# A small attention layer on 8 cores: embedding rows by gather, or by a product of the whole table with zeros and ones

## The chip, the cores and the metric

The kernel runs on all 8 cores of one Trainium2 chip, with no traffic between the cores. Each of the 4 sequences of 1024 tokens is shared by 2 cores. The metric is the device time in microseconds of the slowest core.

## The reference

```
pos = j - (last place at or before j that held token 4) + 2        # 1 from the first token 1 on
h   = table[pos]                                # table: 1026 x 256, float32
x   = layernorm(h)
kv  = (x @ w_kv_down) @ w_kv_up ; q = x @ w_q   # 256 -> 128 -> 2048 ; 256 -> 1024, 16 heads of 64
h   = h + softmax(causal(q k^T / 8)) v @ w_out
h   = h + ffn(layernorm(h))                     # ternary weights and a low-rank term, relu squared
```

## The kernel before, in words

Every core needs keys and values of all 1024 places of its sequence, but computes queries and outputs for 512 of them (every second block of 64). Products near float32 precision are made of float16 pairs: a value is split into a high part (written by ScalarE, ACT) and a low part (value minus high part, written by VectorE, DVE), and TensorE (PE) adds three products. Before a weight matrix is split it is scaled by a power of two (`winv`), found from the matrix itself.

The program is three blocks; in each, every engine has its own list of instructions, written out in a fixed order, and no engine starts the next block before all have ended this one. The first block (lines 222 to 530), which I call the opening, is all that the change touches, except for one wait. The second holds the 16 heads of attention, the third the end of attention and the feed-forward part. The first product of the second block is line 1218, on PE.

In the opening, VectorE finds `pos` for the 1024 places (lines 310 to 338: marks of the tokens 4 and 1, a running maximum within 8 rows of 128, the ends carried over through PE). When the indices are there, GpSimd (POOL) gathers the 1024 rows of the table by 8 indirect DMAs of 128 rows (line 267). Meanwhile two weight matrices of 1 MB each come in on the SP queue (lines 226 and 227). VectorE reduces each matrix to its largest magnitude per partition (`weight_top`, line 291); a diagonal and a product with ones share it among the partitions (lines 295, 482, 525), and `weight_scales` (lines 301 to 306) makes the power of two.

The rows go in two groups of 4 tiles of 128 (`g` = 0, 1). For a group, `statistics` (lines 344 to 349) waits for the rows and takes mean and variance, `root` on ScalarE the square root (line 444), `norm_scales` (lines 355 to 361) refines 1/std, both engines write the normalised rows `xn` (lines 366, 426), PE transposes them (line 504), and `x_high` (434) and `x_low` (374) split the transposed rows into `xT`. `latent` (493) multiplies them by `w_kv_down`, and `lat_high` (439) and `lat_low` (379) split the result, `latT`. The opening ends with `lat_low(1)`. `weight_high` (215) and `weight_low` (220) split the weights in between. `keep_clock` (473) issues products whose results nobody reads. The residual rows `resid` are copied from `emb` by two DMAs (line 232) once all rows are in, and then `w_proj` is loaded (234). `resid` is first read in the third block, in `statistics2` (line 1420).

## Time and profile before

| what | us |
|---|---|
| median of 3 runs (lowest, highest) | 232.33 (232.17, 232.45) |
| the profiled execution | 232.8 |
| its span, slowest core (core 3) | 230.7 |
| spans of the 8 cores | 223.4 to 230.7 |
| busy in the span: PE, DVE, ACT, POOL | 185.4, 162.4, 129.0, 107.9 |

The span is the time from the first to the last instruction of one core. What lies outside it (232.8 less 230.7) is start and end of the execution. Busy shares are averages over the three blocks, so the opening has to be read from the timeline.

### The profile page before, as it was taken

The numbers are of one execution on the slowest core, as the hardware profiler recorded it, in microseconds if no ns is written. First come the engines' busy times: TensorE is split into PE (matmuls) and PEld (weight loads), VectorE is DVE, ScalarE is ACT, GpSimd is POOL, SyncE is SP. The second block draws the span as 40 slices with busy tenths as digits, with TensorE's granted clock in tenths as the row PEclk, the third lists the DMA queues.
The fourth block names the chain that finished last, engine by engine and source line by source line (L and its number), as shares of the span: only waits on it lengthen the run. The fifth ranks groups of instructions, "written<-read, shape, count | busy, mean of one in ns | idle before, by whom it ended". The sixth has DMA issues, their size and how long they took to land. (4 is left out here: it accounts for less than half of the span.)

```text
span 230.7 us, 5490 instructions; the slowest of 8 cores (223.4 to 230.7 us)
## 1 busy us (share of the span) xinstructions
PE 185.4 (80%) x2132; PEld 133.2 (58%) x2132; DVE 162.4 (70%) x388; ACT 129.0 (56%) x238; POOL 107.9 (47%) x147
## 2 busy tenths in 40 slices
PE   1023885896979989999999999999886998956872
PEld 1003663431336758667677677788675897745651
DVE  4334879687777898888987878699888415553584
ACT  2000672322765878779778777786596515234680
POOL 5780000400355774666657556666579730022560
PEclk9999998897999999999999999999999799988998
DMA  6799460167668432432343233423000000000011
GB/s 143 225 116 71 88 203 3 28 146 211 126 130 250 97 68 49 107 71 63 78 102 70 64 77 84 91 64 80 0 3 3 0 3 3 0 0 0 3 45 45
DMA packets 13816, 17.36 MB, mean 75 GB/s; under 512 B 3384, under 2 KB 9824, under 8 KB 13664
## 3 DMA queue, kind: packets, MB, share of 16 engines
q1 hardware_dynamic: 12752, 15.82, 28.6%
q0 software_dynamic: 384, 1.05, 5.1%
q8 instruction: 17, 0.28, 0.5%
q10 hardware_dynamic: 656, 0.16, 0.4%
q14 instruction: 7, 0.06, 0.1%
HBM read 6.51 MB, written 0.52 MB: 30 GB/s over the span
## 5 line engine op out<-in xcount | busy, mean ns | idle before, releaser
L789 POOL TENSOR_TENSOR prob_lo<-prob 128x448 f16<-128x448 f32 (+1 forms) x80 | 78.2, 981 | 58.5 <-ACT prob L870 56.4
L870 ACT ACTIVATE prob<-ps,coef 128x448 f32<-128x448 f32 (+1 forms) x80 | 58.6, 737 | 29.3 <-PE ps L1136 28.8
L1188 PE MATMUL ps<-v_hi,prob 128*128 128x65 f16 x320 | 39.0, 196 | 0.0
L1189 PE MATMUL ps<-v_lo,prob 128*128 128x64 f16 x320 | 38.9, 194 | 0.0
L1136 PE MATMUL ps<-q,k 65*128 65x512 f16 (+7 forms) x128 | 35.7, 291 | 0.0
L1133 PE MATMUL ps<-q,k 128*128 128x512 f16 (+7 forms) x128 | 34.8, 290 | 1.2 <-DMA q<-max_row 1.2
L1189 PEld LDWEIGHTS ps<-v_lo,prob 128*128 128x128 bf16 x320 | 29.4, 100 | 7.4
L1188 PEld LDWEIGHTS ps<-v_hi,prob 128*128 128x128 bf16 x320 | 30.8, 99 | 4.3 <-issue 0.9
L1191 PE MATMUL ps<-v_hi,prob_lo 128*128 128x65 f16 x256 | 33.2, 194 | 0.0
L1077 DVE CUSTOM_DVE_ANT_0 masked_scores<-ps,causal_f 128x512 bf16<-128x512 f32 x32 | 22.0, 689 | 10.2 <-PE ps L1155 10.1
L1135 PE MATMUL ps<-tri,ident_h 128*128 128x64 bf16 x128 | 24.7, 193 | 0.0
L1191 PEld LDWEIGHTS ps<-v_hi,prob_lo 128*128 128x128 f16 x256 | 24.2, 98 | 0.0
L1354 POOL TENSOR_TENSOR r_sq<-relu 128x256 f32<-128x256 f32 x16 | 10.1, 636 | 28.0 <-ACT relu L1400 27.8
L1080 DVE TENSOR_REDUCE row_max<-ps 128x1 f32<-128x512 f32 x32 | 21.9, 684 | 1.7 <-PE ps L1155 1.4
L1155 PE MATMUL ps<-k,q 128*128 128x512 f16 (+1 forms) x72 | 22.7, 343 | 0.0
L1218 PE MATMUL ps<-latT,wkvu 128*128 128x512 f16 x48 | 15.1, 378 | 1.2 <-DVE v_lo L961 0.6
L1136 PEld LDWEIGHTS ps<-q,k 65*128 65x128 f16 x128 | 12.5, 98 | 5.5 <-issue 0.2
L1478 DVE TENSOR_TENSOR rT<-r_sq,rT 128x256 f16<-128x256 f32 x16 | 9.1, 590 | 8.7 <-ACT rT L1378 8.7
L473 PE MATMUL ps<-ident,ones 128*128 128x128 f32 x56 | 9.8, 342 | 6.7 <-DMA emb<-L_tok_weights,pos_idx 6.7
L1213 PE MATMUL ps<-xT,wq 128*128 128x512 f16 x48 | 14.1, 408 | 0.9 <-DVE k_pair L957 0.9
L1225 PE MATMUL ps<-wkvu,latT 128*128 128x256 f16 x84 | 13.8, 272 | 1.1 <-DVE k_pair L957 1.1
L1133 PEld LDWEIGHTS ps<-q,k 128*128 128x128 f16 x128 | 12.5, 99 | 2.6 <-issue 2.4
(225 smaller groups left out, 421.5 us busy)
## 6 DMA issues: line engine op xcount, KB each, us to landing
k<-k_pair SPq DMA_DIRECT2D x48, 128.0 KB, 2.4
q<-q_pair SPq DMA_DIRECT2D x48, 64.0 KB, 2.1
wkvu_f<-L_attn_w_kv_up SPq DMA_DIRECT2D x1, 1024.0 KB, 6.4
wq_f<-L_attn_w_q SPq DMA_DIRECT2D x1, 1024.0 KB, 12.0
wpr_f<-L_ffn_w_proj SPq DMA_DIRECT2D x1, 1024.0 KB, 7.2
wfc_f<-L_ffn_w_fc SPq DMA_DIRECT2D x1, 1024.0 KB, 5.9
wo_f<-L_attn_w_out SPq DMA_DIRECT2D x1, 1024.0 KB, 6.5
resid<-emb SPq DMA_DIRECT2D x2, 256.0 KB, 3.7
```

What stands on the lines that cost most here:

```text
L789: pool.tensor_tensor(prob_lo[:, h % 2, span], prob[:, h % 2, span], prob[:, h % 2, :].bitcast(BF16)[:, 2 * span.start + 1:2 * span.stop:2] ...
L870: act.activation(prob[:, h % 2, g_at[g]:g_at[g] + g_width[g]], ps[:, S_BANK + n % 2, 0:g_width[g]], ACT.Exp, bias=coef[:, 3:4], scale=coef ...
L1077: dve.tensor_tensor_reduce(masked_scores[:, :], bank, causal_f[:, :], 1.0, MASKED, ALU.add, ALU.max, best).then_inc(mx_red, 1)
L1080: dve.tensor_reduce(best, bank, AX_X, ALU.max).then_inc(mx_red, 1)
L1133: pe.matmul(dst, k1[:, r, keys], q1[:, r, qs], start=True, stop=False)
L1135: pe.matmul(dst[:, 0:BLK], ident_h[:, :], tri[:, :], start=False, stop=False)
L1136: ins = pe.matmul(dst, k2[0:HD + 1, r, keys], q2[0:HD + 1, r, qs], start=False, stop=True)
L1155: ins = pe.matmul(bank[:, o:o + w], queries[:, P * t:P * (t + 1)], keys[:, key:key + w], start=(m == 0), stop=(not shared))
L1188: pe.matmul(dst, p_hi, v_hi[:, par, kt, a, :], start=(kt == 0), stop=False)
L1189: pe.matmul(dst[:, 0:HD], p_hi, v_lo[:, par, kt, a, :], start=False, stop=False)
L1191: pe.matmul(dst, prob_lo[:, e, o:end], v_hi[:, par, kt, a, :], start=False, stop=False)
L1218: ins = pe.matmul(bank, wkvu[:, wl, P * p:P * (p + 1)], latT[:, xl, BANK * half:BANK * (half + 1)], start=(m == 0), stop=(m == 2))
```

## The change

The rows that attention needs are no longer gathered. The table's rows 1 to 1025 are loaded in order (row `1 + 128 k + p` in partition `p` of tile `k`, and the last row alone in a ninth tile `KT`), and each table row is normalised once. A matrix `pick` of zeros and ones says which table row belongs to which place, and PE multiplies the normalised rows (a float16 pair) by it; that product is already transposed. Since a place never uses a row beyond its own number plus 2, tile `k` is only multiplied into the columns from `128 k - 2` on. The index of the row is found in 2 rows of 1024 instead of 8 of 128. The residual rows are gathered by 4 indirect DMAs, after the weights, and waited for in the third block. The power of two for a weight matrix comes from the root of its sum of squares (ScalarE: `Square` with an accumulator; PE: a product with ones; ScalarE: `Sqrt`) instead of its largest magnitude.

Loads (SP queue):

```diff
-    sp.dma_start(tok_i[:, :], tokens.rearrange("o (t p) -> (o t) p", p=P)).then_inc(tokens_in, 16)
+    sp.dma_start(tok_i[:, :], tokens.broadcast_to([2, T])).then_inc(tokens_in, 16)
+    sp.dma_start(emb[:, 0:4, :], table[1:1 + T // 2, :].rearrange("(k p) c -> p k c", p=P)).then_inc(rows_in[0], 16)
     sp.dma_start(wkvu_f[:, :], w_kvu).then_inc(w_in[KVU], 16)
+    sp.dma_start(emb[:, 4:KT, :], table[1 + T // 2:1 + T, :].rearrange("(k p) c -> p k c", p=P)).then_inc(rows_in[1], 16)
     sp.dma_start(wq_f[:, :, :], w_q.rearrange("(k p) n -> p k n", p=P)).then_inc(w_in[WQ], 16)
-
-    for i in range(KT):
-        sp.wait_ge(rows_in[i], 16)
-    for half in range(2):
-        sp.dma_start(resid[BLK * half:BLK * (half + 1), :, :],
-                     emb[BLK:P, half:KT:2, :]).then_inc(resid_in, 16)
+    sp.wait_ge(w_in[WQ], 16)
     sp.dma_start(wpr_f[:, :, :], w_proj.rearrange("(k p) n -> p k n", p=P)).then_inc(wpr_in, 16)
-    sp.wait_ge(resid_in, 32)
```

GpSimd (ahead of its masks it also gets an `iota` of 2 x 1024, a `tensor_scalar` of 1 x 1024 and two copies of 512 columns; ScalarE's queue gets one DMA of one row, `rows_in[2]`, behind `wkvd_f`):

```diff
-    for i in range(KT):
+    pool.wait_ge(w_in[WQ], 16)
+    for j in range(NQ):
         pool.indirect_dma_start(
-            emb[:, i, :], None, table,
-            bass.IndirectOffsetOnAxis(ap=pos_idx[:, i:i + 1], axis=0)).then_inc(rows_in[i], 16)
+            resid[:, j, :], None, table,
+            bass.IndirectOffsetOnAxis(ap=pos_idx[:, j:j + 1], axis=0)).then_inc(resid_in, 16)
 
```

VectorE: scales, positions, statistics, picks:

```diff
-    def weight_top(m, w):
-        dve.wait_ge(w_in[m], 16)
-        return dve.tensor_reduce(top[:, m:m + 1], w, AX_X if m == KVU else AX_XY, ALU.max,
-                                 apply_absolute_value=True)
-
-    def diagonals(m, count):
-        dve.tensor_tensor(top_diag[:, 0:count, :], ident[:, :].unsqueeze(1).broadcast_to([P, count, P]),
-                          top[:, m:m + count].unsqueeze(2).broadcast_to([P, count, P]),
-                          ALU.mult).then_inc(diag_ready, 1)
-
-    def weight_scales(m, count, bank):
+    def weight_scales(m, count):
         p2, inv = pow2[:, m:m + count], winv[:, m:m + count]
-        then(dve.tensor_reduce(p2, ps[:, bank, 0:count * P].rearrange("p (c n) -> p c n", c=count), AX_X,
-                               ALU.max))
+        dve.wait_ge(norm_out, 1 if m == KVD else 2)
         then(dve.tensor_single_scalar(p2.bitcast(I32), p2.bitcast(I32), EXP_BITS, ALU.bitwise_and))
-        then(dve.tensor_scalar(p2, p2, 2.0 ** -30, None, ALU.max))
+        then(dve.tensor_scalar(p2, p2, 2.0 ** -30 * SQUARE_SHIFT, 1.0 / SQUARE_SHIFT, ALU.max, ALU.mult))
         then(dve.reciprocal(inv, p2))
-        dve.tensor_scalar(inv, inv, W_TOP, None, ALU.mult).then_inc(winv_ready, 1)
-
-    dve.wait_ge(early_set, 5)
+        dve.tensor_scalar(inv, inv, W_NORM, None, ALU.mult).then_inc(winv_ready, 1)
+
...
+    dve.wait_ge(early_set, 8)
+    dve.wait_ge(start_in, 16)
+    dve.tensor_scalar(start_next[:, :], start_b[:, :], 1.0, None, ALU.add).then_inc(first_set, 1)
+    dve.tensor_scalar(first[:, :], start_b[0:2, :], first_a[:, 0:1], first_b[:, 0:1], ALU.mult, ALU.add)
+    then(dve.scalar_tensor_tensor(found[:, :], tok_i[:, :], marks[:, 0:1], place[:, :],
                                   ALU.is_equal, ALU.mult))
+    dve.tensor_tensor_scan(last_found[:, :], found[:, :], found[:, :], first[:, 0:1], ALU.max,
+                           ALU.max).then_inc(found_ready, 1)
...
+    def statistics():
+        for i in range(KT):
+            if i % 4 == 0:
+                dve.wait_ge(rows_in[i // 4], 16)
+            dve.bn_stats(stats[:, i, :], emb[:, i, :])
+        dve.wait_ge(rows_in[2], 16)
+        then(dve.bn_stats(stats[0:1, KT, :], emb[0:1, KT, :]))
+        dve.wait_ge(edge_set, 2)
+        for i in range(KT):
+            dve.bn_aggr(mv[:, i, :], stats[:, i, :])
+        then(dve.bn_aggr(mv[0:1, KT, :], stats[0:1, KT, :]))
+        dve.tensor_scalar(var[:, :], mv[:, :, 1], EPS, None, ALU.add).then_inc(var_ready, 1)
...
+    def rows_low(g):
+        tiles = ROWS_OF[g]
+        dve.wait_ge(rows_hi, g + 1)
+        dve.tensor_tensor(x_rows[:, 1, tiles, :], xn[:, tiles, :], x_rows[:, 0, tiles, :],
+                          ALU.subtract).then_inc(rows_lo, 1)
+
+    def picks(ks):
+        dve.wait_ge(row_of_out, 2)
+        for k in ks:
+            dve.tensor_scalar(pick[:, k, pick_from(k):], row_of[:, pick_from(k):], row_no[:, k:k + 1],
+                              None, ALU.is_equal).then_inc(picked, 1)
```

`row_of` and `pick` are float16, `row_no` is a float32 column. The order on VectorE is now:

```
start_next, first, found, last_found, alive_row, alive_col, statistics, pos_idx (128 x 4),
picks(range(5)), norm_scales (once, 9 tiles), normalised 2, 3, 4, 7 and the last row, rows_low(0) (1280 columns),
weight_scales(KVD, 2), picks(range(5, KT)), pick_last, rows_low(1) (1024 columns),
weight_low(0), x_low(0, 0), x_low(0, 1), weight_low(1), x_low(1, 0), lat_low(0), weight_scales(WQ, 1), lat_v0,
x_low(1, 1), weight_low(2), coefficients, lat_low(1)
```

ScalarE:

```diff
+    def square(m, w, unused):
+        act.wait_ge(w_in[m], 16)
+        act.activation(unused, w, ACT.Square, scale=SQUARE_SHIFT,
+                       accum_out=squares[:, m:m + 1]).then_inc(squared, 1)
+
+    def norm(m, count, n):
+        act.wait_ge(norm_ps, n)
+        act.activation(pow2[:, m:m + count], ps[:, TOP_BANK, m:m + count], ACT.Sqrt).then_inc(norm_out, 1)
```

Its order is now:

```
row_of: Relu of 2 x (128 x 512) from PSUM; square(KVD) 256 columns, square(KVU) 2048; Sqrt of var; norm(KVD);
normalise(0): 2 tiles, then the high part of tiles 0 to 4; normalise(1): 2 tiles, then the high part of tiles 5 to 8;
weight_high(0), x_high(0, 0), x_high(0, 1), weight_high(1), fbT, square(WQ) 2048, x_high(1, 0), lat_high(0),
norm(WQ), fbv_f, weight_high(2), x_high(1, 1), weight_high(3), lat_high(1)
```

PE:

```diff
+    def picked_x(g, k):
+        tiles = range(5 if g == 0 else KT)
+        for xl in range(2):
+            for i in tiles:
+                first_col = max(pick_from(i), BANK * g)
+                ins = pe.matmul(ps[:, KC * g + k, first_col - BANK * g:BANK],
+                                x_rows[:, xl, i, P * k:P * (k + 1)], pick[:, i, first_col:BANK * (g + 1)],
+                                start=(xl == 0 and i == 0), stop=(g == 0 and xl == 1 and i == tiles[-1]))
+            if g:
+                ins = pe.matmul(ps[:, KC * g + k, BANK - 2:BANK], x_rows[0:1, xl, KT, P * k:P * (k + 1)],
+                                pick_last[:, :], start=False, stop=(xl == 1))
```

Its order is now:

```
row_of: 4 products of 512 columns over 2 rows or 1; indices: 8 of one column; sum of squares; keep_clock(10);
picked_x(0, 0), picked_x(0, 1), transpose of fast_b, picked_x(1, 0), latent(0), fbv, sum of squares of w_q,
picked_x(1, 1), latent(1), keep_clock(4)      (before: keep_clock of 9, 5, 5, 5 and 4)
```

Here `pick_from(k)` is `max(128 k - 2, 0)`. `picked_x(0, ...)` waits for `rows_lo` 1 and 5 picks, `picked_x(1, 0)` for `rows_lo` 2 and all picks.

## Rows read from the trace of the kernel before

**Rows 1.** The slowest core: span, and mean clock granted to TensorE.
```profile
core 3: 230.7 us, clock 0.967
```

**Rows 2.** From the page: the chain that ended last, by engine.
```profile
PE 9%; DVE 5%; ACT 1%; issue 1%
```

**Rows 3.** Timeline of core 3: start, duration, engine, line, operation, count [idle before].
```profile
6.37 1.17 POOL L267 DMA_INDIRECT emb<-L_tok_weights,pos_idx  x1 [1.96 <-DVE pos_idx L338]
...
20.85 0.43 DVE L344 BATCH_NORM_STATS2 stats<-emb 128x6 f32<-128x256 f32 x1 [1.22 <-DMA emb<-L_tok_weights,pos_idx]
21.31 0.38 DVE L347 BATCH_NORM_AGGREGATE mv<-stats 128x2 f32<-128x6 f32 x4
21.73 0.17 DVE L349 TENSOR_SCALAR var<-mv 128x4 f32<-128x4 f32 x1
...
22.95 0.17 DVE L355 RECIPROCAL rstd<-std 128x4 f32<-128x4 f32 x1
...
23.95 0.16 DVE L361 SCALAR_TENSOR_TENSOR minus_mean<-mv,rstd 128x4 f32<-128x4 f32 x1
...
42.16 1.46 PE L1218 MATMUL ps<-latT,wkvu 128*128 128x512 f16 x6 [0.30 <-PEq L222]
...
227.82 0.43 DVE L1463 TENSOR_TENSOR res<-res,h 128x256 f32<-128x256 f32 x1
```

**Rows 4.** The same two instructions on core 1, a fast one.
```profile
36.60 1.46 PE L1218 MATMUL ps<-latT,wkvu 128*128 128x512 f16 x6 [1.19 <-PEq L222]
...
220.50 0.43 DVE L1463 TENSOR_TENSOR res<-res,h 128x256 f32<-128x256 f32 x1
```

**Rows 5.** The same on core 4.
```profile
40.18 1.46 PE L1218 MATMUL ps<-latT,wkvu 128*128 128x512 f16 x6 [0.30 <-PEq L222]
...
225.94 0.42 DVE L1463 TENSOR_TENSOR res<-res,h 128x256 f32<-128x256 f32 x1
```

**Rows 6.** Core 4, first 20 us: DMA issues, size, us from issue to landing.
```profile
wq_f<-L_attn_w_q SPq DMA_DIRECT2D x1, 1024.0 KB, 12.4
...
start_b<-start ACTq DMA_DIRECT2D x1, 0.5 KB, 5.0
```

**Rows 7.** Core 3, by line and form: busy us, mean ns of one | idle before.
```profile
L315 DVE TENSOR_TENSOR_SCAN last_found<-found 8x128 f32<-8x128 f32 x2 | 0.8, 450 | 0.0
...
L220 DVE SCALAR_TENSOR_TENSOR wkvu<-wkvu_f,winv,wkvu 128x1024 f16<-128x1024 f32 x2 | 2.6, 1280 | 0.0
...
L374 DVE TENSOR_TENSOR xT<-ps,xT 128x512 f16<-128x512 f32 x4 | 2.6, 684 | 0.7 <-ACT xT L434 0.7
...
L366 DVE TENSOR_SCALAR xn<-emb,mv,rstd 128x256 f32<-128x256 f32 x4 | 1.5, 407 | 0.0
...
L344 DVE BATCH_NORM_STATS2 stats<-emb 128x6 f32<-128x256 f32 x8 | 3.1, 419 | 6.6 <-DMA emb<-L_tok_weights,pos_idx 6.6
...
L325 DVE TENSOR_SCALAR alive_row<-col,start_b 128x128 f32<-128x128 f32 x1 | 0.3, 266 | 0.0
...
L323 DVE TENSOR_SCALAR place_T<-place_T,start_b 128x8 f32<-128x8 f32 x1 | 0.2, 212 | 0.0
...
L215 ACT ACTIVATE wkvu<-wkvu_f,winv 128x1024 f16<-128x1024 f32 x2 | 2.3, 1134 | 0.0
...
L439 ACT ACTIVATE latT<-ps 128x512 f16<-128x512 f32 x2 | 1.2, 586 | 0.5 <-PE ps L493 0.5
```

**Rows 8.** Timeline of PE on core 3: fillers before and after the clock's rise, and `latent`.
```profile
20.87 4.00 PE L473 MATMUL ps<-ident,ones 128*128 128x128 f32 x18 [6.65 <-DMA emb<-L_tok_weights,pos_idx]
...
26.81 1.38 PE L473 MATMUL ps<-ident,ones 128*128 128x128 f32 x10
28.44 1.46 PE L493 MATMUL ps<-xT,wkvd 128*128 128x512 f16 x6 [0.24 <-DVE xT L374]
```

**Rows 9.** Timeline of core 3, third block: two columns on DVE beside a POOL product.
```profile
202.82 1.39 POOL L1354 TENSOR_TENSOR r_sq<-relu 128x256 f32<-128x256 f32 x2 [0.53 <-ACT relu L1400]
...
203.76 0.47 DVE L1438 TENSOR_SCALAR tmp<-tmp 128x2 f32<-128x2 f32 x1
```

More of the change, by code:

```diff
@@ new lines, in norm_scales @@
+                    def norm_scales():
+                        dve.wait_ge(std_ready, 1)
+                        then(dve.reciprocal(rstd[:, :], std[:, :]))
+                        then(dve.tensor_tensor(tmp[:, :], rstd[:, :], rstd[:, :], ALU.mult))
+                        then(dve.tensor_tensor(tmp[:, :], tmp[:, :], var[:, :], ALU.mult))
+                        then(dve.tensor_scalar(tmp[:, :], tmp[:, :], -0.5 * X_SCALE, 1.5 * X_SCALE, ALU.mult, ALU.add))
+                        then(dve.tensor_tensor(rstd[:, :], rstd[:, :], tmp[:, :], ALU.mult))
+                        dve.scalar_tensor_tensor(minus_mean[:, :], mv[:, :, 0], -1.0, rstd[:, :],
+                                                 ALU.mult, ALU.mult).then_inc(rstd_ready, 1)
@@ L386, in coefficients @@
                                                  ALU.mult, ALU.mult)
-                    weight_top(KVD, wkvd_f[:, :, :])
-                    then(weight_top(KVU, wkvu_f[:, :]))
-                    diagonals(KVD, 2)
-                    statistics(0)
-                    dve.wait_ge(top_shared, 1)
-                    weight_scales(KVD, 2, TOP_BANK)
-                    norm_scales(0)
+                    statistics()
+                    dve.wait_ge(idx_ps, 1)
+                    dve.tensor_scalar(pos_idx[:, :], ps[:, IDX_BANK, 0:NQ], 0.0, 1.0, ALU.max,
+                                      ALU.add).then_inc(idx_ready, 1)
@@ new lines, in _ @@
+                    picks(range(5))
+                    norm_scales()
+                    for i in range(2, 5):
+                        ins = normalised(slice(0, P), i)
+                    ins.then_inc(xn_ready2, 1)
+                    normalised(slice(0, P), 7)
+                    normalised(slice(0, 1), KT).then_inc(xn_ready2, 1)
+                    rows_low(0)
+                    weight_scales(KVD, 2)
+                    picks(range(5, KT))
+                    dve.tensor_scalar(pick_last[:, :], row_of[0:1, T - 2:T], 1.0 * T, None, ALU.is_equal).then_inc(picked, 1)
@@ L395, in _ @@
+                    rows_low(1)
                     dve.wait_ge(winv_ready, 1)
                     weight_low(dve, 0)
+                    x_low(0, 0)
+                    x_low(0, 1)
                     weight_low(dve, 1)
-                    x_low(0)
-                    statistics(1)
-                    norm_scales(1)
+                    x_low(1, 0)
                     lat_low(0)
-                    then(weight_top(WQ, wq_f[:, :, :]))
-                    diagonals(WQ, 1)
-                    x_low(1)
```

303 lines of the change are left out of this document (157 added, 146 removed).

## The prediction

> **What bounds the kernel now.** I read the list of cores first. The slowest is core 3, and the time is its time [rows 1]. Then the chain of waits: its shares add up to 16% of the span, so it tells of the last 37 us only and nothing of the opening, where the change is [rows 2]. So I went to the timeline, and there the reader is to look for one instruction, the first product of the second block. It starts at 42.16 on core 3, at 36.60 on core 1 and at 40.18 on core 4 [rows 3 to 5]. From there to the end of the last result (start plus duration) it is 186.1, 184.3 and 186.2 us. The cores thus differ by 5.6 us in the opening and by 1.9 us behind it: the kernel's time is an opening of 42.2 us, 186.1 us of work that the change leaves alone, and 2.45 us after the last result (230.7 less 228.25).
>
> Why core 3 is late in the opening: its gathers are issued from 6.37 us on, but the fourth tile's statistics start at 20.85, after a wait for the DMA, and the variance is there at 21.9 [rows 3]. All else in the opening hangs on that. The rows are the last thing to arrive.
>
> **The change, part by part.** I follow a core like core 4, whose small `start` value lands late (0.7 + 5.0 = 5.7 us) [rows 6].
>
> *Positions.* VectorE now waits for `start` first: two small steps to 5.95, marks over 1024 columns at the price of the 1024-column operation, 1.28, to 7.2, then the scan. Two scans of 128 columns show 0.45 us each; with a fixed part like that of a small operation (0.17, as `var` has it) a column costs 2.2 ns, so 1024 cost 2.4 to 2.6: 9.8 us [rows 3, 7]. The upper bound, 8 x 0.45 = 3.6, would still end at 10.8. GpSimd's new operations run beside this. Four row products of 512 columns on an unwarmed clock and two Relu bring `row_of` to ScalarE by some 12.2 us, then the squares take 0.4 and about 2 us (twice 1.13 less one fixed part) [rows 7]: done at 14.7, ahead of the variance below. Should `Sqrt` need a table of its own loaded, its square roots have until the end of the picks (17 us), so 2 us for that are hidden.
>
> *The table.* Before, the SP queue's 2 MB had landed at 1.6 + 12.4 = 14.0 on core 4, with gathers in between [rows 6]. Now 2 MB end with the second half of the table, without gathers beside them. I take 12.3; the bounds are 10.5 (half a megabyte less at the same start would land that early) and 14.0. The first four statistics are then done. Behind the landing: four statistics at a pitch of 0.33 and one for the last row, 1.75 together; nine aggregates at 0.075 (four took 0.38), 0.75; `var` and steps, 0.25: 2.75 us [rows 3, 7]. Variance at 15.05, which is 6.8 us earlier than on core 3 before. From here on the new kernel does more.
>
> *Picks.* Five comparisons with 1024, 898, 770, 642 and 514 columns, 3848 in all, stand between variance and `norm_scales`. No float16 VectorE operation from SBUF to SBUF is in the rows. The nearest are float32 ones with a pointer scalar: 8 columns 212 ns, 128 columns 266 ns, so 0.45 ns a column, two columns per cycle of a DVE whose ordinary operation needs about 1.04 ns (684 ns at 512 columns) [rows 7]. A two-column `tensor_scalar` also waited until a GpSimd operation had ended (0.47 us instead of 0.17, ending at 204.23, the GpSimd one at 204.21), so this form uses something that both engines share [rows 9]. If two float32 columns go per cycle, half-size elements may go faster still. Bounds: 5 x 0.16 + 3848 x 0.26 ns = 1.8 us at the lower end, twice the float32 rate again, and 0.8 + 3848 x 1.04 ns = 4.8 us at the upper end. I take 1.8, since the rows show the fast form at work, and add 0.4 for a gather's lock on GpSimd, below. With `pos_idx` 0.2 and `norm_scales` 1.2 (22.95 to 24.11) [rows 3], 1/std is there at 15.05 + 0.2 + 1.8 + 0.4 + 1.2 = 18.65. I call this T.
>
> The Trainium skill ("VectorE: DVE Perf Modes", section "The perf-mode tier table") lets `tensor_scalar` take four 16-bit elements a cycle in SBUF and two of float32. The trace agrees on the float32 half, with 0.45 ns a column; the other half no run here shows. By it, an estimate, the picks cost the 1.8 us above; without any such mode 4.8 us.
>
> *From T to the end of the opening*, by a walk over three engines (columns on ACT 0.84 ns + 0.3 us, DVE 1.04 ns + 0.15 us, `latent` six products in 1.46 us [rows 7, 8]):
> - ScalarE writes two tiles (1.1) and the high part of 1280 columns (1.35), VectorE the low part (1.5): T + 4.05. Nothing covers this. The old kernel transposed float32 rows and needed no pair here.
> - `picked_x(0, k)` streams 2 x 1288 columns each, `picked_x(1, k)` 2 x 3336. PE has stood still for some 5 us by then, and fillers after such a pause took 4.00 us for 18 where later ones took 1.38 for 10, that is 2.5 for 18 [rows 8]. So the first two run at about half speed, 4.3 us together: T + 8.4. `picked_x(1, 0)` at full speed 2.95, `latent(0)` 1.4, small ones 0.8, `picked_x(1, 1)` 2.95: T + 16.5. If PE stays warm, 2 us less; if it never warms, 6 more.
> - ScalarE in its gaps must fit `weight_high(1)`, the square of `w_q` (2 us) and two `x_high`; it is at T + 12.8 with `x_high(1, 0)`, before PE asks. It hides under PE's products.
> - Then `x_high(1, 1)` 0.6, `x_low(1, 1)` 0.7, `latent(1)` 1.45, `lat_high(1)` 0.6, `lat_low(1)` 0.7, block end 0.3: T + 21.0. `weight_low(2)` lies beside `latent(1)`.
>
> The opening ends at 18.65 + 21.0 = 39.65 instead of 42.16. The old kernel needed 20.3 us from variance to this point, the new one 24.6: the 6.8 us from the table are mostly spent again.
>
> *At nothing*: `resid`'s four gathers and the single wait (first read in the third block), `w_proj` loaded sooner, the removed maxima and diagonals (replaced by ScalarE's squares, off the path), other shifts of scale.
>
> *Sum.* 39.65 + 186.1 + 2.45 = 228.2 us of span; 2.1 us lie outside it (232.8 less 230.7), and the profiled execution is 0.45 above the median of 232.33: 229.8 us, 2.5 less than before.
>
> **The rivals.**
> - *Picks at one column a cycle*: 3.0 us more, 232.8, within noise of no change or just above it. For it: `xn` with two pointer scalars shows 407 ns at 256 columns, near the 419 of the statistics [rows 7]. Against it: the slope of 0.45 ns and the wait on GpSimd.
> - *GpSimd's lock (slower).* The four new gathers are let go by `pos_idx` and by `w_q`, which lands at about 15 us, just as picks and `normalised` begin, and each keeps GpSimd for 0.95 to 1.17 us [rows 3]. If each holds VectorE's fast form as the product did in [rows 9], it costs up to 4 x 1.05 = 4.2, less the 0.4 counted, 3.8 us: 233.6. It makes the kernel slower once more than 2.9 us of waits lie between the first pick and the last `normalised`. Against it: an indirect DMA is not an arithmetic operation, and the old trace has none beside a fast-form operation. The Trainium skill ("SBUF — State Buffer", section "Who interferes with whom") has a fast-form VectorE operation and a GpSimd one exclude each other for a whole instruction, and the trace agrees for arithmetic.
> - *Better than the sum*: the table's second half lands at 10.5 everywhere (-1.8), and the slowest core is no longer one with 186.1 us behind the opening, but 184.3 (-1.8): 226.2.
> - *It doesn't do what it says*, the rows being not what core 3 waits for: excluded by the 1.2 us waits before each statistic [rows 3].
>
> **How the numbers follow.** Forecast 0.47, better 0.15, one column a cycle 0.15, lock 0.23. A change under 0.2% (0.5 us) can't be told from none by these runs. The forecast's own spread of about 1.5 us leaves a little on the other side: faster 0.43 + 0.15 + 0.04 + 0.03 = 0.65; same 0.02 + 0.05 + 0.02 = 0.09; slower 0.26. Range: from 226.5, just inside the better case, to 233.6, the lock. The forecast's own range is 228.3 to 231.3.
>
> **What would show it right or wrong.** Line 1218's first product on the slowest core at 39 to 40 us, and the cores' openings within 2 us of each other. `var` at 15 us. Each first-group pick at 0.3 to 0.5 us; 1.2 us for the first one is the rival. GpSimd's DMA_INDIRECT between picks of over 0.9 us would be the lock. PE's idle time before `picked_x(0, 0)` ended by `rows_low`, first products at half speed, then PE unbroken to `picked_x(1, 1)`. I am wrong if the table's second half lands after 14 us, if ScalarE or VectorE is what `picked_x(1, 1)` or `latent(1)` waits for longer than 0.5 us, or if the part behind line 1218 changes by over 1.5 us.

## The result, and the profile after

The changed kernel took 235.59 us (median of 10, 234.13 to 239.51) beside 232.22 (230.07 to 242.13) for the kernel before: ratio 1.0162, 95% interval 1.0123 to 1.0201. It is slower by 3.4 us where the forecast had it 2.5 us faster. Where an interval is given here, disturbed executions are left out of it on both sides; medians are over all.

The cores after (answering [rows 1]): span and granted TensorE clock.

```profile
core 0: 229.5 us, clock 0.978
core 5: 233.8 us, clock 0.954
core 6: 233.7 us, clock 0.954
```

The opening on core 5, from the timeline after (start, duration, engine, line, operation, count, idle before and what ended it), answering [rows 3]; rows in between are left out, and the old line 1218 is now 1279:

```profile
10.80 1.39 DVE L357 BATCH_NORM_STATS2 stats<-emb 128x6 f32<-128x256 f32 x4
15.54 1.40 DVE L357 BATCH_NORM_STATS2 stats<-emb 128x6 f32<-128x256 f32 x4 [3.35 <-DMA emb<-L_tok_weights]
18.02 0.17 DVE L364 TENSOR_SCALAR var<-mv 128x9 f32<-128x9 f32 x1
18.18 1.76 DVE L389 TENSOR_SCALAR pick<-row_of,row_no 128x1024 f16<-128x1024 f16 x5
18.99 1.18 POOL L311 DMA_INDIRECT resid<-L_tok_weights,pos_idx  x1 [3.82 <-DVE pos_idx L412]
21.00 1.78 DVE L377 TENSOR_SCALAR xn<-emb,mv,rstd 128x256 f32<-128x256 f32 x5
25.16 4.56 PE L557 MATMUL ps<-pick,x_rows 128*128 128x512 f16 x20 [4.00 <-DVE x_rows L383]
29.77 2.27 PE L557 MATMUL ps<-pick,x_rows 128*128 128x512 f16 x8
32.07 1.58 PE L557 MATMUL ps<-pick,x_rows 128*128 128x512 f16 x8
40.67 1.46 PE L546 MATMUL ps<-xT,wkvd 128*128 128x512 f16 x6 [1.50 <-DVE xT L395]
43.81 1.46 PE L1279 MATMUL ps<-latT,wkvu 128*128 128x512 f16 x6 [0.79 <-PEq L250]
```

VectorE has done the first half and stands 3.35 us until the second half of the table is there at 15.5. The picks are quick. PE waits 4.0 us for `rows_low`, and its first 20 products take 4.56 us. The second block starts at 43.81, where core 3 before had 42.16. From there to the last result it lasts 187.8 us on this core and 185.1 to 189.7 over the cores, where before had 184.1 to 186.2.

Where the second block loses, on the same core (timeline of SP, ScalarE and PE):

```profile
64.39 0.25 ACT L925 ACTIVATE max_row<-ps 4x128 f16<-4x128 f32 x1
66.38 0.58 SPq L804 DMA_DIRECT2D q<-q_pair  x1
67.00 1.90 SPq L805 DMA_DIRECT2D k<-k_pair  x1
68.95 0.65 SPq L809 DMA_DIRECT2D q<-max_row  x1
70.79 0.38 PE L1194 MATMUL ps<-q,k 128*128 128x512 f16 x1 [2.24 <-DMA q<-max_row]
75.71 0.27 ACT L925 ACTIVATE max_row<-ps 4x128 f16<-4x128 f32 x1 [0.81 <-PE ps L1174]
```

ScalarE has written head 1's row of maxima at 64.64. SP issues its DMA only at 68.95: it is busy laying out head 3, and one of these issues takes 1.90 us instead of 0.58. PE waits 2.24 us for the row. Core 3 before issued it at 65.72, 2.9 us after it was written (here 4.3), and PE waited 1.16 us:

```profile
65.72 0.63 SPq L748 DMA_DIRECT2D q<-max_row  x1
67.62 0.38 PE L1133 MATMUL ps<-q,k 128*128 128x512 f16 x1 [1.16 <-DMA q<-max_row]
```

On core 5 after, the clock then falls. The 15 us from 25.0 us into the block on (columns: window, length, busy time and count of PE, PEld, DVE, ACT, POOL, granted clock, DMA share, GB/s):

```profile
68.80:83.80 15.00, 13.01 (x144) 8.19 (x145) 8.61 (x17) 8.20 (x14) 6.89 (x10) 0.89 0.57 145
```

and the same 15 us of the block on core 3 before:

```profile
67.20:82.20 15.00, 14.58 (x183) 9.43 (x184) 11.35 (x22) 10.69 (x18) 8.68 (x12) 1.00 0.59 152
```

The measure for this loss is the interval between two `max_row` activations. From head 1's to head 2's it is 11.3 us here (64.39 to 75.71) and 8.5 on core 3 before (62.55 to 71.02). The later intervals of both kernels agree within 0.2 us, but for a few of the one that is called B below. Behind the last row of maxima the time differs from core to core in both kernels (54.2 to 56.0 us before, 54.6 to 56.4 after); that part is not explained here.

### The profile page after: what moved, and what is told of

Its sections match the earlier page's. It is cut to its first block and busy times, and to the rows that moved or that the text cites. A ratio compares the mean times of both kernels' runs of the same rounds, so it can differ in the third digit from the quotient of the medians.

```text
span 233.8 us, 5542 instructions; the slowest of 8 cores (228.9 to 233.8 us)
## 1 busy us (share of the span) xinstructions
PE 191.9 (82%) x2152; PEld 132.9 (57%) x2152; DVE 163.0 (70%) x380; ACT 138.1 (59%) x250; POOL 113.1 (48%) x153
## 5 line engine op out<-in xcount | busy, mean ns | idle before, releaser
L931 ACT ACTIVATE prob<-ps,coef 128x448 f32<-128x448 f32 (+1 forms) x80 | 58.4, 735 | 30.0 <-PE ps L1197 29.5
L1250 PE MATMUL ps<-v_lo,prob 128*128 128x64 f16 x320 | 38.8, 194 | 0.0
L1249 PE MATMUL ps<-v_hi,prob 128*128 128x65 f16 x320 | 38.8, 195 | 0.0
L1138 DVE CUSTOM_DVE_ANT_0 masked_scores<-ps,causal_f 128x512 bf16<-128x512 f32 x32 | 22.0, 688 | 11.3 <-PE ps L1216 11.3
L1415 POOL TENSOR_TENSOR r_sq<-relu 128x256 f32<-128x256 f32 x16 | 10.1, 635 | 27.4 <-ACT relu L1461 27.1
L1279 PE MATMUL ps<-latT,wkvu 128*128 128x512 f16 x48 | 15.6, 389 | 1.7 <-PEq L250 0.8
L1132 DVE TENSOR_REDUCE row_max<-ps 128x2 f32<-128x512 f32 x16 | 11.0, 690 | 5.7 <-PE ps L1221 5.6
L557 PE MATMUL ps<-pick,x_rows 128*128 128x512 f16 (+4 forms) x52 | 11.6, 384 | 4.0 <-DVE x_rows L383 4.0
## 6 DMA issues: line engine op xcount, KB each, us to landing
wkvu_f<-L_attn_w_kv_up SPq DMA_DIRECT2D x1, 1024.0 KB, 12.4
```

Of the source, the lines that this page charges most:

```text
L931: act.activation(prob[:, h % 2, g_at[g]:g_at[g] + g_width[g]], ps[:, S_BANK + n % 2, 0:g_width[g]], ACT.Exp, bias=coef[:, 3:4], scale=coef ...
L1138: dve.tensor_tensor_reduce(masked_scores[:, :], bank, causal_f[:, :], 1.0, MASKED, ALU.add, ALU.max, best).then_inc(mx_red, 1)
L1249: pe.matmul(dst, p_hi, v_hi[:, par, kt, a, :], start=(kt == 0), stop=False)
L1250: pe.matmul(dst[:, 0:HD], p_hi, v_lo[:, par, kt, a, :], start=False, stop=False)
L1279: ins = pe.matmul(bank, wkvu[:, wl, P * p:P * (p + 1)], latT[:, xl, BANK * half:BANK * (half + 1)], start=(m == 0), stop=(m == 2))
```

## The experiments

Eighteen kernels. All rows of this table are read from the timelines of the 8 cores (us): the variance `var`, the first product of the second block, the block's length to its last result, interval A (head 1's row of maxima to head 2's) and B (head 2's to head 3's). The times are medians. Each ratio is to runs of the kernel before made beside that kernel (medians 231.5 to 232.5), so small differences are better read from the ratios.

| kernel | var | first product | block | A | B | time | ratio to before |
|---|---|---|---|---|---|---|---|
| before | 16.8-21.9 | 36.6-42.2 | 184.1-186.2 | 7.9-8.6 | 8.4 | 232.22 | |
| after | 17.1-18.2 | 41.6-43.8 | 185.1-189.7 | 8.3-13.2 | 8.4-9.2 | 235.59 | 1.0162 |
| e1 | 16.3-19.7 | 41.3-45.2 | 184.0-189.9 | 8.3-11.4 | 8.4-9.5 | 236.52 | 1.0198 |
| e2 | 12.8-16.3 | 39.8-42.5 | 184.7-190.0 | 7.9-11.6 | 8.4-10.0 | 234.28 | 1.0091 |
| e3 | 15.8-20.0 | 39.0-43.2 | 184.3-189.9 | 8.0-11.4 | 8.4-9.6 | 235.61 | 1.0155 |
| e4 | 16.6-22.4 | 33.6-38.8 | 183.9-186.0 | 8.2-8.6 | 8.4 | 228.72 | 0.9859 |
| e5 | 16.0-19.2 | 41.2-44.2 | 185.4-190.3 | 7.4-7.7 | 8.4-10.4 | 237.34 | 1.0226 |
| e6 | 16.3-21.2 | 33.5-38.1 | 185.4-190.5 | 7.4-7.7 | 8.4-10.1 | 230.52 | 0.9938 |
| e7 | 12.6-15.9 | 37.9-41.6 | 185.6-188.8 | 7.7 | 8.4-9.5 | 233.66 | 1.0092 |
| e8 | 14.9-18.2 | 39.0-43.7 | 184.1-187.6 | 8.4-10.9 | 8.4-9.7 | 233.94 | 1.0097 |
| e9 | 14.7-19.0 | 39.0-44.5 | 183.9-187.9 | 8.1-11.1 | 8.4-9.2 | 234.86 | 1.0095 |
| e10 | 16.0-18.5 | 43.4-46.0 | 185.0-189.4 | 8.4-12.8 | 8.4-9.3 | 238.59 | 1.0291 |
| e11 | 16.4-20.7 | 35.0-40.7 | 185.9-189.2 | 9.2-11.4 | 8.4-9.5 | 232.60 | 1.0038 |
| e12 | 16.8-20.6 | 33.7-37.3 | 183.1-185.0 | 7.4-7.7 | 8.4-9.1 | 227.00 | 0.9825 |
| e13 | 16.1-19.6 | 41.7-44.5 | 183.1-186.9 | 7.4-7.7 | 8.4-11.7 | 234.14 | 1.0146 |
| e14 | 13.3-16.1 | 38.8-41.6 | 183.9-188.8 | 7.4-7.7 | 8.4-12.4 | 234.76 | 1.0170 |
| e15 | 16.8-22.0 | 33.6-39.0 | 183.1-187.0 | 7.4-7.7 | 8.4-10.0 | 228.28 | 0.9830 |
| e16 | 15.7-19.7 | 40.9-44.8 | 183.2-187.1 | 7.4-7.7 | 8.4-10.4 | 234.95 | 1.0105 |
| e17 | 17.2-19.3 | 42.1-44.3 | 183.1-185.9 | 7.6-7.7 | 8.4 | 232.81 | 1.0047 |
| e18 | 16.5-21.9 | 34.6-38.7 | 183.2-186.0 | 7.7 | 8.4 | 226.20 | 0.9768 |

**e1: loads out of the way.**

```diff
+ w_fc, u and w_out are loaded in the opening, behind w_proj
- their loads in the second block (lines 815, 816, 820)
```

> The changed kernel, with the loads of w_fc, u and w_out (2 MB) moved from the second block to the opening, behind w_proj. Theory A: in the changed kernel all eight cores enter the second block within 2.2 us of each other (41.6 to 43.8), so their 1 MB loads at its start collide with the heads' small DMAs, PE waits 2 to 3.3 us for the row of maxima around 65 us, its granted clock falls to one half and 2 to 5 us go (behind the first product of the second block 185.1 to 189.7 us, before 184.1 to 186.2). Then here this stretch takes 184 to 186 us on all cores, the waits for the row of maxima fall under 1 us, and the time is 2 to 4 us below the changed kernel (231.5 to 233.5). Rival B: the stretch is longer for a reason that has nothing to do with those loads (other places of the tiles in memory, chance of the clock); then nothing moves: 235 to 236. Rival C: the loads in the opening delay something there: openings later than 43.8.

236.52, ratio 1.0177 to 1.0218: no gain. Interval A is over 11 us on three cores, so the loads alone are not its cause. They come back in e17.

**e2, e3: the opening's two suspects.**

```diff
 e2  the load of the table's second half stands ahead of w_kv_up's
 e3  - keep_clock(10)
     + keep_clock(22)      (ahead of the first picked product)
```

> The changed kernel, with the table's second half loaded ahead of w_kv_up. In the changed kernel the first half, issued first, lands at 10.25 us, w_kv_up at 14.0, the second half at 15.5 and w_q at 18.05, though they are issued within 2 us. Theory A: the queue serves them mostly in order, so the second half lands about 3.5 us earlier (near 12), var comes at 14.5 to 15 instead of 17 to 18 us; w_kv_up lands at 15.5 and its square ends near 17.8, beside the picks. Opening 2.5 to 3 us shorter (39 to 41), time 232.5 to 233.5. Theory B: the four loads share the engines and order hardly counts: second half at 14.5 or later, less than 1 us gained.

> The changed kernel with 22 instead of 10 calls of fillers ahead of the picking products, so that PE's pause of 4.0 us before them falls to about 1 us. Theory A: the first two picking products run at full speed, 2.6 us instead of 4.56, and picked_x(1, 0) 3.2 instead of 3.9; the opening gets 1.5 to 2.6 us shorter, the time 233 to 234. Theory B: ScalarE (w_q's square, then x_high(1, 0)) becomes what PE waits for and less than 0.7 us is left: 235. Theory C: the fillers end late and delay the picking products: openings later than before.

e2 brought some 1.3 us (1.0046 to 1.0135, which overlaps the interval of after a little). On its core 7 all eight statistics run without a break and the variance is there 3.4 us sooner than on core 7 after:

```profile
9.72 2.85 DVE L357 BATCH_NORM_STATS2 stats<-emb 128x6 f32<-128x256 f32 x8 [0.95 <-DMA emb<-L_tok_weights]
13.64 0.17 DVE L364 TENSOR_SCALAR var<-mv 128x9 f32<-128x9 f32 x1
14.72 1.91 ACT L454 ACTIVATE wkvu<-wkvu_f 128x2048 f16<-128x2048 f32 x1 [3.06 <-DMA wkvu_f<-L_attn_w_kv_up]
18.28 0.21 DVE L368 RECIPROCAL rstd<-std 128x9 f32<-128x9 f32 x1 [2.75 <-ACT std L488]
```

The last two lines show where half of that went. ScalarE takes its root only behind the square of w_kv_up, whose load is now the later one, and VectorE stands 2.75 us for it (1.5 to 2.8 us on the eight cores, in after nothing; 1.7 to 2.9 us in e7, which has the same order of loads). So from variance to first product e2 needs 26.0 to 27.4 us, where the changed kernel needs 24.3 to 25.6. A root ahead of that square was not tried.

In e3 variance to first product shrank from about 25 to 23 us, but nothing of that reached the time (1.0131 to 1.0178), with variances up to 20.0 and interval A up to 11.4.

**e4: squares without the table.**

```diff
 before, and: square(KVD), square(KVU), square(WQ), Sqrt on ScalarE
-  weight_top, diagonals and their maxima on VectorE
```

> The kernel before with the second part of the change alone: the powers of two for all three weight matrices from sums of squares on ScalarE, taken while it waits for the gathered rows, instead of maxima on VectorE; rows still gathered. Theory: in the kernel before, the maximum of w_q (2.28 us) with diagonal, product and scales stands on VectorE ahead of x_low(1) and latent(1), on the path. Without it x_low(1) runs at 34.1 instead of 36.4 us on the slowest core, the opening ends near 38.4 instead of 42.2, time 3 to 4 us below the kernel before: 228.2 to 229.3. Rival: the squares hold back the first root on the cores whose rows come early (they have 4 tiles in at 15.8 to 16 us, w_q lands at 13.6 to 14.3 and its square ends at 16.5), and the time of the slowest core moves by under 1.5 us. So the change's loss would lie in the table part alone.

228.72, interval 0.983 to 0.9888: this half of the change alone is worth 3.3 us (it takes w_q's square early, the change takes it late). Core 3 before (first line) and of e4:

```profile
33.91 2.28 DVE L291 TENSOR_REDUCE top<-wq_f 128x1 f32<-128x2048 f32 x1
22.26 0.17 DVE L340 TENSOR_SCALAR var<-mv 128x4 f32<-128x4 f32 x1
38.80 1.46 PE L1208 MATMUL ps<-latT,wkvu 128*128 128x512 f16 x6 [0.79 <-PEq L224]
```

Variance to first product takes 16.4 us; before it took 20.3. What went from this stretch is VectorE's work on maxima, above all the 2.28 us for w_q, which stood right ahead of the second group's `x_low`. So the table, put on top of the squares, costs 235.59 less 228.72, 6.9 us.

**e5, e6: the row of maxima first on SP.** The same edit in the changed kernel and in e4's:

```diff
+    send_maxima(s + 1)
     if is_head(s + 3):
         lay_out(s + 3)
-    send_maxima(s + 1)
```

> The changed kernel, with one change of order on SP's queue in the second block: the DMA of head s+1's row of maxima (q<-max_row) is issued ahead of the five DMAs that lay out head s+3, not behind them. Theory H: the cores that lose 2 to 5 us behind the first product of the second block lose it because one issue ahead of q<-max_row takes 1.4 to 2.5 us instead of 0.58; PE then waits 2.0 to 3.3 us for that row at about 25 us into the block, and the granted clock is 0.77 to 0.89 in the 15 us after. With the row's DMA issued first, PE's wait for it is under 1.5 us on every core, the clock there 1.00, and the time from the first product to the end of the last result 184 to 186 us on all cores instead of 185 to 190: slowest core 43.8 + 185.5, time 233.0 (232.3 to 233.8). Rival: the long issues belong to a place in the queue and strike other DMAs that PE waits for as well, or the cores' clock falls for another reason: 187 to 190 us stay on some cores and the time is 235 to 236.

> The kernel before with squares on ScalarE instead of maxima (rows still gathered), and the same change of order on SP's queue. The control: there no core waits more than 1.3 us for the row of maxima and the clock is 1.00 after it, so theory H gives only what is left of that wait, 0 to 1 us: 228.2 (227.5 to 228.9). If the order is worth something by itself in every kernel, 226 to 227.5. If laying out a head later makes PE wait for it, slower than 229.

The wait went as theory H said: A is 7.4 to 7.7 us on all cores of both kernels and the clock there 1.00. The time did not: 1.0152 to 1.0301, and e6 is slower than e4. The layouts now come later, and the loss moved to B (10.4 us on core 0 of e5) and to intervals further on (in e5 up to 8.9 us where after has 7.2). The place was right, the remedy wrong.

**e9, e8: why the table's second half is late.**

```diff
 e9  - table[...].rearrange("(k p) c -> p k c", p=P)
     + table[...].rearrange("(p k) c -> p k c", p=P)
 e8  + sp.wait_ge(rows_in[1], 16)
       sp.dma_start(wq_f[:, :, :], ...)
```

> The changed kernel, but each partition loads four neighbouring rows of the table (4 KB in one piece) in each half, instead of four rows 128 apart (1 KB each). The rows then stand in other places than the matrix of zeros and ones says, so wrong rows are picked; all amounts of work and all sizes are the same. It asks why the table's second half lands at 15.5 us on core 5 instead of the forecast 12.3. Theory S (short pieces move slowly): both halves land 2 to 3 us earlier, variance at 15 to 16 us on all cores, second block at 40 to 41.5 us, time 232 to 234. Rival Q (the loads of one queue share the engines, w_q's megabyte among them, and all come out late whatever their pieces): landing within 0.7 us of before, variance at 17.1 to 18.2, time 235 to 236.

> The changed kernel with SP waiting for the table's second half before it issues the load of w_q. It asks again why that half lands at 15.5 us and not at 12.3; larger pieces did not change it. Theory Q (loads of one queue go side by side and share the engines, so w_q's megabyte, issued 0.6 us behind, takes its share while the half is on its way): it lands 1.5 to 2.5 us earlier, variance at 15 to 16.5 us, second block at 40 to 42 us; w_q itself lands at 19 to 21 us, early enough for its squares at about 30. Time 233.8 (232.8 to 234.8). Rival: the engines work in the order of issue, w_q takes nothing from it, variance stays at 17.1 to 18.2 us and the time at 235 to 236.

e9 picks other rows than the tokens ask for; its amounts of work are the same. Neither theory holds. The middle of the eight variances is 17.4 us in e9 and 17.0 in e8, where it was 17.3, and single cores come down to 14.7 and 14.9; but e3, whose loads are those of after, has 15.8 to 20.0 too. The times are a little below after (ratios 1.0095 and 1.0097), e8's as theory Q had it, but not by its way. On core 3 of e8 the second half comes at 15.59 although w_q was issued just then:

```profile
10.67 1.41 DVE L358 BATCH_NORM_STATS2 stats<-emb 128x6 f32<-128x256 f32 x4 [1.91 <-DMA emb<-L_tok_weights]
15.58 0.38 SPq L258 DMA_DIRECT2D wq_f<-L_attn_w_q  x1
15.59 1.41 DVE L358 BATCH_NORM_STATS2 stats<-emb 128x6 f32<-128x256 f32 x4 [3.51 <-DMA emb<-L_tok_weights]
```

Only taking the megabyte of w_kv_up from ahead of it (e2) moved the middle by more than 3 us, to 14.0. Before, the same queue had 2 MB there at 12.3 to 14.3 us; why the table's 2 MB need until 14.4 to 15.5 us is open.

**e7: all that helped, with the row first.**

> The changed kernel with the table's second half loaded ahead of w_kv_up, keep_clock(22) instead of 10 ahead of the first picked product, and the row of maxima first on SP's queue: all that helped or should help the table version. Alone the first gave -1.3 us, the second took 1.5 us out of the way from variance to the second block but lost it behind it. If they add, the second block starts at 39 to 41 us and lasts 185.5: time 230.0 (229.2 to 231.2), still behind 228.7, the squares without the table. Rival: losses behind the first product stay, 232 to 234.

233.66 (1.0049 to 1.0135): the opening came as forecast, 37.9 to 41.6 us, but the block took up to 188.8.

**e10, e11: moving the instruction packets.** The DMA view lists instruction queues too. On core 5 after, the window 66 to 67 us, just ahead of the long issue at 67.00, has

```profile
q8 instruction: 1, 0.02, 9.5%
```

On all 8 cores before and of e4 that packet comes 29 to 31 us into the block. After, it comes at 22.6 to 23.4 us on cores 0, 1, 4, 5, 6 and 7, all of which but core 0 lose time (A 10.9 to 13.2), and at 29.5 and 31.6 on cores 3 and 2, which lose none in A (core 2 has 9.2 for B). The Trainium skill ("Runtime: NRT & Kernel Launch", section "Instruction fetch mechanics") says that an engine's instructions are refilled in blocks of 16 KiB, 256 instructions, and that this is mostly hidden. The trace agrees with the size (17 packets, 0.28 MB on the profile's page of core 5 after); against "mostly hidden" speaks e11 below.

```diff
 e10 (after), e11 (e4's kernel): in PE's opening
+    for _ in range(140):
+        pe.wait_ge(queries_set, 2)      (e11: squared, 1; two such waits make one instruction)
```

> The changed kernel with 70 more instructions on PE in the opening, each a wait for semaphores that are already set, placed where PE stands still (13.5 to 16.2 us). Nothing else differs. In the traces so far a packet of an instruction queue of 20 KB comes at the same moment as a long DMA issue on SP. With the change it comes 22 to 23 us into the second block on the cores that lose time, while SP lays out head 3 and is to send the row of maxima of head 1; before it came at 29 to 30 us, when SP had nothing to issue. The change has some 73 PE instructions more ahead of the block. Theory F (these packets are PE's instruction fetch, and their place follows PE's instruction count): 70 more move the packet from 22 to about 15 us into the block; the issues of head 3's layout take 0.6 us, PE's wait for the row is under 1.5 us, the clock after it 1.00, and the interval from head 1's row to head 2's 8.5 us instead of 10.9 to 13.2 on all cores. From the first product to the end of the last result 184 to 186 us: time 233.2 (232.3 to 234). Rival: the packets belong to another engine or to time: they stay at 22 us and so do the losses, 235.6.

> The reverse: the kernel before with squares on ScalarE (228.7 us, no core loses time at head 2), with 70 waits that are already fulfilled added on PE where it stands still in the opening. Theory F: the instruction packet moves from 29 to 31 us into the second block to about 22, where SP issues head 3's layout; an issue there then takes 1.3 to 2.5 us on most cores, PE waits over 2 us for head 1's row, the clock falls to 0.77 to 0.89, the interval from head 1's row to head 2's grows from 8.5 to 10.9 or more on some cores, and the block takes 187 to 189 us on them: time 231.0 (230.0 to 232.5). Rival: nothing moves, 228.7 (228.1 to 229.3).

e11 is the telling one. The packets moved to 19.7 to 20.6 us into the block, and a kernel in which no core had lost time there now loses it on every core: A is 9.2 to 11.4 us instead of 8.2 to 8.6, the clock 0.89 on five cores, the time 232.60 instead of 228.72. Core 5, timeline and (second fence) its instruction queue from 60 to 61 us:

```profile
59.87 2.73 SPq L730 DMA_DIRECT2D k<-k_pair  x2
60.58 0.25 ACT L856 ACTIVATE max_row<-ps 4x128 f16<-4x128 f32 x1
65.14 0.63 SPq L740 DMA_DIRECT2D q<-max_row  x1
71.85 0.27 ACT L856 ACTIVATE max_row<-ps 4x128 f16<-4x128 f32 x1 [0.81 <-PE ps L1105]
```

```profile
q8 instruction: 1, 0.02, 10.9%
```

Not all of the 3.9 us is that: the 70 instructions also kept PE busy past the squares, and the first product is 1.9 us later on the slowest core. In e10 the packets moved to 17.8 to 20.5 us on seven cores, not to the forecast 15: SP still lays out head 3 then, and A is 8.9 to 12.8. On core 3 alone it came at 15.9, and there A is 8.4 and the block 185.0 us. The first products were some 2 us later: 238.59.

Theory F is right in kind. Counted in the traces, PE has 201 instructions ahead of the block in e4, 205 before, 248 after (43 more, not the 73 of the expectation), 271 in e11, 296 in e3 and 318 in e10, and by and large the packet comes the sooner, the more they are (e3: 17.4 to 21.2 us). It is wrong in the distance, and the packet alone does not do it: on cores 4 and 5 of e1 and 6 and 7 of e8 it comes at 22.6 to 23.2 us, no issue beside it is long, and A is 8.5 at most. Nor does every long issue have a packet. What the two runs show is that more PE instructions ahead of the block bring the loss to a kernel that had none; how a packet makes an issue of SP long, no trace shows.

**e12, e13: head 1's row from ScalarE's queue.** In e4's kernel and in the changed one:

```diff
     act.activation(max_row[:, h % 2, :], ...).then_inc(sc_out, 1)
+    if h == 1:                      (and SP no longer sends this row)
+        act.wait_ge(sc_out, n + 1)
+        act.dma_start(q2[HD:HD + 1, h % 4, :]..., max_row[:, h % 2, :]).then_inc(mx_row, 16)
```

> The kernel before with squares on ScalarE, and one DMA moved from SP's queue to ScalarE's: the row of maxima of head 1, issued by ScalarE right behind the activation that writes it, so it stands behind no layout. In the run with the row ahead of head 3's layout this interval was 7.4 to 7.7 us instead of 8.5, but heads laid out later lost it again. Here the layouts stay where they were. If the gain of 1 us stays: block 184.6, time 227.7 (227.2 to 228.4). Rival: ScalarE's 0.6 us of issue and its wait push the exponentials behind it, or the SP wait it replaces was no bound: 228.7 (228.2 to 229.5).

> The changed kernel, and head 1's row of maxima issued by ScalarE behind the activation that writes it, instead of by SP behind head 3's layout. It takes away only what an instruction packet at 20 to 23 us into the block can delay. If the whole loss behind the first product is that row coming late, the interval from head 1's row to head 2's is 7.4 to 7.9 us on all cores (it was 8.3 to 13.2), the clock stays 1.00 there and the block lasts 183.5 to 185.5 us instead of 185 to 190: time 232.3 (231.5 to 233.2), which leaves nothing over 1% against the kernel before, and that from the opening. Rival: head 3's own layout, delayed by the same issue, is then late instead: 234 to 235.6.

e12 took 227.00, interval 0.977 to 0.9879. e13 took 234.14 (1.0065 to 1.0227), with A at 7.4 to 7.7 but B up to 11.7. The rival was right in kind, not in place. Core 5 of e13:

```profile
62.38 0.67 ACTq L930 DMA_DIRECT2D q<-max_row  x1
66.17 0.57 SPq L820 DMA_DIRECT2D wo_f<-L_attn_w_out  x1
66.85 3.04 SPq L799 DMA_DIRECT2D k<-k_pair  x2
69.53 0.27 ACT L926 ACTIVATE max_row<-ps 4x128 f16<-4x128 f32 x1
72.66 0.66 SPq L809 DMA_DIRECT2D q<-max_row  x1
78.03 0.38 PE L1199 MATMUL ps<-q,k 128*128 128x512 f16 x1 [3.32 <-DMA q<-max_row]
```

Head 2's row is ready at 69.80, SP issues it at 72.66 behind head 4's layout, and PE has it 5.4 us later; w_out's megabyte was issued at 66.17, and e17 asks whether that is why.

**e14: the best table version.** e2's order, e8's wait, e3's fillers, e13's row.

> All that helped the table version: table first, w_kv_up next, w_q held until the table's second half is there, keep_clock(22), head 1's row issued by ScalarE. The question is whether loading the whole table can beat the gather at all. With the second block at 38 to 41 us on the slowest core and 184.5 us behind it: 229.3 (228.3 to 230.5). That is faster than the kernel before, but slower than gathered rows with squares and the same row on ScalarE, 227.0. Rival: an early variance is worth more than I think, the second block starts below 37.5 us everywhere and the time is under 227.

234.76 (1.0094 to 1.0245), a miss: first product at 38.8 to 41.6 us as forecast, but B up to 12.4. The gathered rows of e12 stay ahead by over 7 us. This does not show that no table version could win: the wait for ScalarE's root that e2 shows was left in.

**e16, e15: heads 1 and 2.**

```diff
-    if h == 1:
+    if h in (1, 2):
```

> The changed kernel with the rows of maxima of heads 1 and 2 issued by ScalarE. With head 1's alone, the loss went on some cores to the next interval (9.7 to 11.7 us instead of 8.4): on core 5 head 2's row was written at 69.53, issued by SP at 72.66 behind head 4's layout and the load of w_out, and PE waited 3.3 us for it. Theory R: what PE lacks is only a row of maxima queued on SP behind layouts and a megabyte. Then both intervals are 7.4 to 8.6 us on all cores, the clock there 1.00 and the block lasts 182.5 to 184.5 us everywhere: time 232.0 (231.2 to 233.0), about as before, though the second block starts 2 us later. Rival: the loss goes on to head 3's row or to the layouts (intervals over 9.5 us further on), 234.

> Gathered rows, squares on ScalarE, and the rows of maxima of heads 1 and 2 issued by ScalarE. With head 1's alone this was 227.0; two of eight cores had 9.1 us for the next interval instead of 8.4, not the slowest ones. Theory R gives 0 to 0.7 us more: 226.6 (226.0 to 227.3). Rival: a second 0.7 us issue on ScalarE delays exponentials, 227.3 to 228.

In e16 the block lasts 183.2 to 183.5 us on five cores, as theory R has it. On cores 0, 3 and 6 B is still 9.4 to 10.4. The time, 234.95 (1.0046 to 1.0164), is not better than e13's by the median and hardly by the ratio. e15 (228.28, 0.9781 to 0.9879) is not faster than e12 and has B at 9.3 and 10.0 on two cores. Core 3 of e16:

```profile
67.74 1.48 SPq L820 DMA_DIRECT2D wo_f<-L_attn_w_out  x1
72.67 0.60 ACTq L930 DMA_DIRECT2D q<-max_row  x1
79.19 0.38 PE L1199 MATMUL ps<-q,k 128*128 128x512 f16 x1 [1.65 <-DMA q<-max_row]
```

Nothing held the row's issue at 72.67 up, and still PE had it only at 79.19, 6.5 us later, where core 5 after had its row 1.8 us after the issue (68.95 to 70.79). What is left is w_out's load beside it.

**e17, e18: rows from ScalarE and early loads.** e16 and e15 with e1's edit.

> The changed kernel with the rows of maxima of heads 1 and 2 issued by ScalarE, and with w_fc, u and w_out loaded in the opening behind w_proj. In the run with the two rows alone, head 2's row on core 3 was issued at once (72.67) and PE still waited for it until 79.19: 6.5 us to landing, beside w_out's megabyte issued at 67.74. Theory L: what was left of the loss is this load in the row's way. Then head 1's row to head 2's is 7.4 to 7.7 us, head 2's to head 3's 8.4 to 8.6 on all cores, and the block lasts 182.5 to 184.0 us everywhere; with the first product at 41.3 to 45.2, as when the loads were early: time 232.3 (231.3 to 233.5). Rival: the wait has another cause, intervals over 9.3 us stay on some cores, 234 to 235.

> Gathered rows, squares on ScalarE, the two rows issued by ScalarE, and the same early loads (they come behind the gathers there). Theory L: the interval from head 2's row to head 3's is 8.4 to 8.6 us on all cores, not up to 10.0, and the block 182.5 to 184.0 us; first product 33.6 to 38.9 as before: time 226.3 (225.5 to 227.2), the best so far. Rival: 4 MB in the opening's end and the block's begin slow the first layouts: over 227.5.

Theory L holds in both for what it says of A and B: A is 7.6 to 7.7 us and B 8.4 on all sixteen cores, and 13 of them have a block of 183.1 to 184.1 us. The other three have 185.9 to 186.0, with 55.9 us behind the last row of maxima instead of 53.9 to 54.7. e17 took 232.81 (1.0017 to 1.0077), e18 226.20 (0.972 to 0.9815), the lowest median of all, though its interval overlaps e12's. So the loss behind the first product had two causes, each of which hid the other: rows queued on SP behind layouts (e1 left this one) and a megabyte beside them (e16 left that one). With both gone the second block costs the same in both kernels, and what is left between e17 and e18, 6.6 us, is the opening with the whole table (first products at 42.1 to 44.3 and at 34.6 to 38.7 us).

## Why the prediction was wrong, step by step

The sum for the slowest core, forecast against core 5 after:

| term | forecast | measured | difference |
|---|---|---|---|
| variance | 15.05 | 18.19 | +3.1 |
| variance to T (picks, scales) | 3.6 | 2.8 | -0.8 |
| T to the first product | 21.0 | 22.8 | +1.8 |
| the second block | 186.1 | 187.8 | +1.7 |
| the end, and outside the span | 4.1 | 4.0 | -0.1 |
| time | 229.8 | 235.6 | +5.8 |

- **The landing of the table's second half** failed most: 12.3 forecast with an upper bound of 14.0, 15.5 measured (14.4 to 15.5 over the cores), past the 14 us that the prediction had named as a sign of being wrong. I took the time at which 2 MB had landed before, less 1.7 us for the gathers that were gone. Nothing of that came. The first half alone took 9.1 us from issue to landing; before, the first load of the queue, a megabyte, had taken 6.4 us on core 3 and 9.2 on core 4, the core that the prediction follows. Behind the landing the steps were right: variance 2.65 us later, forecast 2.75.
- **Positions and squares** ran late too, with nothing lost by it on this core: the scan took 3.00 us (forecast 2.4 to 2.6), `row_of` was complete at 13.6 (12.2), and the squares ended at 16.1 (14.7), still ahead of a variance that was itself late. With the variance early, in e2, ScalarE's root behind them cost 1.5 to 2.8 us.
- **Picks** right: five in 1.76 us, forecast 1.8. One column a cycle is refuted. The rule of "VectorE: DVE Perf Modes", section "The perf-mode tier table", in the Trainium skill, four 16-bit elements a cycle, agrees with this row.
- **The lock** did not come. The first gather on GpSimd stood in the middle of the picks (18.99), and they took no longer.
- **T to the first product**: `rows_low(0)` at T + 4.1 and the cold PE (4.56 us for the first 20 products, forecast 4.3) were right. `picked_x(1, 0)` was not at full speed: 2.27 + 1.58 us, forecast 2.95, as the granted clock stayed at 0.50 until 31 us. The rest of the 1.8 us is 0.1 to 0.4 us in each of several small steps. The 1.50 us that `latent(1)` waits for VectorE is over the 0.5 named as a sign of being wrong, but the sum had 1.3 for it.
- **"186.1 us of work that the change leaves alone"** failed. But for one wait no instruction of it was changed, yet with more PE instructions ahead of it SP's issues fell otherwise, and it lasted up to 189.7 us. The 1.7 us in the table above understate it by luck of the cores: A cost 2.9 us more on core 5 after than on core 3 before, while the part behind the last row of maxima took 1.3 us less. In e17, where rows and loads are out of each other's way, it is 183.1 to 184.1 on seven cores.
- **The maxima "at nothing"** was wrong as a reading of the kernel before: e4 shows 3.3 us for them. The walk from T had the new order in it, so the sum was not hurt, but with the two halves of the change priced apart (squares -3.3, table +6.9) the forecast would have looked different.
- The cores did come closer together (41.6 to 43.8 instead of 36.6 to 42.2), as forecast. But the fast ones lost 5 us, and the slowest lost 1.7 instead of gaining 2.5.

What stays open is why the table's 2 MB land 1 to 2 us later than the weights' 2 MB before, and why the packet comes 7 us later on cores 2 and 3 than on the others.

## What to carry to other kernels

Price the parts of a change apart, and run each alone: here one half gained 3.3 us and the other lost 6.9. When an opening becomes denser in instructions, ask what it shifts behind it: a DMA that PE waits for, queued behind others on one issuing engine, has a slack that a single long issue uses up. A small transfer on which PE hangs is best issued by the engine that made its data, with no megabyte beside it (e18, 2.5 us under e4).

## What the hardware showed that was not expected

- A DMA issue on SP takes 0.58 us as a rule and 1.0 to 2.9 us now and then; some of these stand beside an instruction packet (0.02 MB), and with 70 PE instructions added ahead (e11) both moved. Not every long issue has one, nor has every packet a long issue.
- After PE had stood 2.2 us for head 1's row the granted clock was 0.89 over the 15 us above, a mean of its levels of 1.2 and 2.4 GHz (core 5 after); after 1.2 us there it stayed 1.00 (core 3 before), but so it did after 3.3 us for head 2's row (core 5 of e13).
- A row of 1 KB took 5.4 us (e13) and 6.5 us (e16) from issue to PE's use beside a megabyte's load, and 1.8 us on core 5 after.
- A GpSimd `tensor_scalar` over one partition and 1024 columns took 4.76 us, and VectorE's scan over 1024 columns 3.00 us; both were hidden behind the table's load on core 5 after.
